# Layer 0's one-hot compares: the row of column numbers in PSUM as fp32 instead of in SBUF as bf16

**Trace summary.** One profiled execution on the slowest core, in us unless ns is written; L12 is line 12 of the kernel. 1 busy time (PEld: TensorE's weight loads), 2 busy tenths in 40 slices (PEclk: granted clock), 3 DMA queues, 4 the chain that ended last, 5 costly groups with the idle time before them and its releaser, 6 DMA issues.

```text
span 12854.3 us, 138414 instructions
## 1 busy us (share of the span) xinstructions
PE 7050.3 (55%) x26735; PEld 5559.8 (43%) x26735; DVE 5492.7 (43%) x13723; ACT 1285.2 (10%) x4110; POOL 9654.6 (75%) x9989
## 2 busy tenths in 40 slices
PE   5444444444444533333333333347777777777777
PEld 4444444444444533333333333335555555555555
DVE  6555555555555333333333333343333333333332
ACT  1000000000000000000000000011111111111111
POOL 5777777777777677777777777767777777777777
PEclk5555555555555555555555555555555555555555
DMA  3333333333333333333333333343333333333333
GB/s 112 88 88 88 89 88 88 88 89 88 88 88 89 105 92 92 92 92 92 92 92 92 92 92 92 92 106 87 87 86 86 87 86 87 86 86 86 87 86 93
DMA packets 980878, 1162.54 MB, mean 90 GB/s; under 512 B 504975, under 2 KB 752753, under 8 KB 980603
## 3 DMA queue, kind: packets, MB, share of 16 engines
q0 software_dynamic: 319200, 490.93, 19.9%
q1 hardware_dynamic: 661546, 671.36, 15.5%
q10 hardware_dynamic: 112, 0.04, 0.0%
HBM read 651.86 MB, written 509.46 MB: 90 GB/s over the span
## 4 chain that ended last, share of the span: by engine, by line
POOL 44%; issue 33%; DMA 12%; DVE 11%; POOLq 1%; PE 0%; DVEq 0%; ACT 0%; ACTq 0%; SPq 0%
POOL rows_ring L453 42%; DMA rows_ring<-table,src_ring 11%; DVE state_ring L979 7%; DVE rows_ring L964 3%; POOL agg L488 2%; POOLq L263 1%; DVE act_t L858 0%; PE bank L543 0%; DVEq L963 0%; PE bank L518 0%; DMA agg<-running,row_ring 0%; DMA resid<-in_x 0%; POOLq L451 0%; DMA fix_vals<-running,fix_row 0%; DMA running<-fix_vals,fix_row 0%
## 5 line engine op out<-in xcount | busy, mean ns | idle before, releaser
L453 POOL DMA_INDIRECT rows_ring<-table,src_ring x9675 | 9337.0, 965 | 3046.2 <-issue 2792.6
L598 PE MATMUL bank<-w_edge_sb,attr_ring 32*128 32x96 f32 x12900 | 3150.6, 427 | 2460.6 <-DMA attr_ring<-in_ea 2459.5
L964 DVE TENSOR_TENSOR rows_ring<-bank,rows_ring 128x480 f32<-128x480 f32 x1935 | 1272.4, 658 | 6556.3 <-DMA rows_ring<-table,src_ring 6533.8
L598 PEld LDWEIGHTS bank<-w_edge_sb,attr_ring 32*128 32x128 f32 x12900 | 2842.9, 324 | 2703.4 <-issue 2612.7
L979 DVE SCALAR_TENSOR_TENSOR state_ring<-state_ring,keep_ring,rows_ring 128x96 f32<-128x96 f32 x9675 | 3113.6, 322 | 445.3 <-DVE rows_ring L964 126.5
L616 PE MATMUL bank<-attr_ring,w_h_sb 18*96 18x512 f32 x1290 | 1297.7, 1107 | 929.6 <-DMA attr_ring<-in_ea 927.4
L606 PE MATMUL bank<-lo_hot,hi_hot 128*98 128x128 bf16 x3225 | 496.6, 319 | 2181.7 <-DVE hi_hot L958 2181.7
L629 PE MATMUL bank<-w_e_sb,hid_ring 97*128 97x96 f32 x6450 | 1579.4, 432 | 0.0
L629 PEld LDWEIGHTS bank<-w_e_sb,hid_ring 97*128 97x128 f32 x6450 | 1423.8, 329 | 178.7 <-issue 178.7
L606 PEld LDWEIGHTS bank<-lo_hot,hi_hot 128*98 128x98 bf16 x3225 | 360.5, 194 | 2337.3 <-DVE hi_hot L958 2337.1
L761 ACT ACTIVATE keep_ring<-keep_mul,far_below 128x5 f32 (+1 forms) x1290 | 385.7, 299 | 7788.5 <-DVE state_ring L979 7788.0
(11 more groups left out here) (101 smaller groups left out, 1077.5 us busy)
## 6 DMA issues: line engine op xcount, KB each, us to landing
running<-state_ring SPq DMA_DIRECT2D x1935, 240.0 KB, 2.0
rows_ring<-table,src_ring POOLq DMA_INDIRECT x9675, 2.6
attr_ring<-in_ea SPq DMA_DIRECT2D x1290, 80.0 KB, 2.2
src_ring<-in_src SPq DMA_DIRECT2D x1935, 2.5 KB, 1.7
attr_ring<-in_ea SPq DMA_DIRECT2D x645, 45.0 KB
feat_dram<-feat_t SPq DMA_DIRECT2D x42, 336.0 KB, 3.7
prev_t<-feat_dram SPq DMA_DIRECT2D x42, 336.0 KB, 3.5
table<-store SPq DMA_DIRECT2D x28, 336.0 KB, 2.4
```

The lines of the kernel that those rows point to most:

```text
L453: pool.indirect_dma_start(rows_ring[:, r, c, :], None, table[k][:, :], bass.IndirectOffsetOnAxis(ap=src_ring[:, r, c:c + 1], axis=0),).the ...
L598: last = nc.tensor.matmul(term[r][:, c * D:c * D + D], attr_ring[0:DE0, r, c * P:c * P + P], w[:, :], start=True, stop=True)
L964: v.tensor_tensor(flat(rows_ring[:, r]), term[r][:, 0:BD], flat(rows_ring[:, r]), join).then_inc(combined[k], 1)
```

**Starting point.**

| | before |
|---|---|
| time, median of 3 runs | 12868.99 us (12863.92 to 12872.89) |
| span of the profiled execution | 12854.3 us |
| GpSimd (POOL) busy | 9654.6 us, 75% |
| TensorE (PE) busy | 7050.3 us, 55% |
| VectorE (DVE) busy | 5492.7 us, 43% |
| ScalarE (ACT) busy | 1285.2 us, 10% |
| DMA, mean over the span | 90 GB/s |
| chain that ended last, by engine | POOL 44%, issue 33%, DMA 12%, DVE 11% |
| chain that ended last, largest line | POOL gathers (L453) 42% |

**Computes.**

```python
def _egnn_conv(x, src, dst, edge_attr, W_msg, W_edge, W_root, b):   # twice
    msg = x[src] @ W_msg + edge_attr @ W_edge
    agg = jax.ops.segment_max(msg, dst, num_segments=x.shape[0])
    agg = jnp.where(jnp.isneginf(agg), 0.0, agg)
    return agg + x @ W_root + b
...
h = jax.nn.relu(edge_attr @ W1.T + b1)                               # third round
w = h @ W2.T + b2
agg = jax.ops.segment_sum(w * x[src], dst, num_segments=x.shape[0])
return jax.nn.relu(x @ Ws.T + bs + agg @ Wn.T + bn)
```

**Modification.** The row of column numbers is copied from int32 to an fp32 row in columns 128 to 255 of PSUM bank 6 instead of to a bf16 row in SBUF. Column 0 of that bank takes a small product after layer 0's edge stage; nothing else of the bank is used before that. The digits' ring becomes fp32. The one-hot rows stay bf16 in SBUF.

```diff
-        digit_ring = sb("digit_ring", [P, RING, 2, SB], BF16)
+        digit_ring = sb("digit_ring", [P, RING, 2, SB])
...
-        iota_b = sb("iota_b", [P, P], BF16)
...
+        iota_ps = bank[6][:, P:2 * P]
...
-                v.tensor_copy(iota_b[:, :], iota_i[:, :])
+                v.tensor_copy(iota_ps, iota_i[:, :])
...
                             v.tensor_tensor(lo_hot[:, r], digit_ring[:, r, 0, :, None].to_broadcast([P, SB, P]),
-                                            iota_b[:, None, :].to_broadcast([P, SB, P]), ALU.is_equal)
+                                            iota_ps[:, None, :].to_broadcast([P, SB, P]), ALU.is_equal)
                             v.tensor_tensor(hi_hot[:, r], digit_ring[:, r, 1, :, None].to_broadcast([P, SB, HI]),
-                                            iota_b[:, None, 0:HI].to_broadcast([P, SB, HI]), ALU.is_equal
+                                            iota_ps[:, None, 0:HI].to_broadcast([P, SB, HI]), ALU.is_equal
                                             ).then_inc(s_hot, 1)
```

**Estimate beforehand.** GpSimd's back-to-back gathers were taken to bound layer 0's edge stage. 52 ns times 3225 gathers is 168 us, so 12869 - 168 = 12701 us; the forecast was 12703 us, range 12685 to 12775.

**Effect.** Faster: a run takes 1.3% less time than it did.

The kernel with the change took 12693.86 us, median of 4 runs (12690.25 to 12695.24), against 12869.56 us before, median of 4 (12863.92 to 12872.89). The ratio is 0.9865, with a 95% interval of 0.9853 to 0.9877: faster by 176 us, or 1.35%. The profiled execution has a span of 12693.5 us, against 12854.3 us before: 160.8 us less.

A forecast was written before the change was run, and what follows sets the result against it.

The forecast's parts named there:

- The mechanism: Layer 0's edge stage: a compare with both inputs in SBUF holds up the start of GpSimd's gather, 52 ns per gather.
- each term of the sum: Layer 0's edge stage: 52 ns times 3225 gathers is 168 us, taken from 12869 us; nothing else on GpSimd's path moves.
- one reading beside the sum: Layer 0's edge stage: a gather that starts among the short fp32 state updates takes 0.94 us.
- A part of the delay: Layer 0's gathers: some delay may stay, from compares' writes or more starts in state updates; a third left gives 12757 us.
- The slower way: Layer 0: delay not bound to the second SBUF input, fp32 doubles compares and the 168 us; about 13037 us, chance slower 0.03.

**Why the prediction was right.**

The forecast was 12703 us, with a range of 12685 to 12775, from 168 us of gain less a little; the measured time is 12693.86 us, 176 us under the 12869.56 us before. The mechanism held, and so did each term of the sum; one reading beside the sum was too smooth.

**What sets the pace.** The forecast took GpSimd, which issues five gathers per batch back to back, as what bounds layer 0's edge stage. That held: GpSimd's busy time fell by 160.4 us and the profiled span by 160.8 us.

**The main cause.** In each batch VectorE runs two compares, a low one over 128 columns and a high one over 98. A compare with both inputs in SBUF held up every gather that started 0.1 us or more after its own start, to the end of the compare less 0.13 us. With the row of column numbers in PSUM the compare holds up none. Before the change, gathers that started within a low or a high compare took 1.491 and 1.113 us on average, after it 0.942 and 0.941, and together these meetings had cost 51.8 ns per gather, or 167 us over layer 0's 3225. It is the place and not the type: with the row as fp32 in SBUF the kernel took 12857.79 us, as slow as the one before (12859.30 us in the same set of runs), and with bf16 digits against the row in PSUM 12690.83 us. And it is not VectorE's load: the same two compares added to layer 1 made the kernel 12822.92 us with the row in SBUF, and 12696.10 us with it in PSUM.

The Trainium skill, page "SBUF — State Buffer", section "SBUF: two separate sides", says that a VectorE operation with two SBUF inputs takes a port pair that it shares with GpSimd, against a GpSimd operation that reads SBUF, and that whichever starts second blocks. The trace agrees for the gather that starts second (1.50 us instead of 0.94). For the other order it shows a much shorter block: in layer 0 before the change (500 to 4000 us), low compares that started up to 0.02 us after a gather took 0.837 us on average (84 of them), and those that started 0.04 to 0.14 us after one took 0.818 (68); with the row in PSUM both took 0.814. So a gather that starts first held the compare up by some 0.02 us, not for its own 0.94 us. That a port is what the two meet on is the Trainium skill's account; the runs show only that the place of the second input decides.

**The size.** The forecast took the ceiling, layer 0's 52 ns per gather over layer 1's, times 3225: 168 us. The gathers' busy time fell by 161.1 us in the traces (9337.0 to 9175.9); the medians say 176 us against the first set of runs of the kernel before, and against the second set (12859.30 us) the nearly identical kernel with bf16 digits is 168 us faster. The kernel before varies from 12848.78 to 12875.07 us between runs, so these runs do not tell 161, 168 and 176 us apart.

**What the compares cost.** The forecast put a compare from PSUM at about the old length, by the add that already read PSUM. The low and the high compare measured 816 and 658 ns, after 825 and 660. VectorE still waits 2.3 us per batch for gathered rows (1310.9 us over 558 batches).

**What was forecast to stay.** A part of the delay was allowed for, in case it came from what the compares write, or gathers met the state updates more often. Neither happened: the compares still write to SBUF and delay nothing, and gathers that start among the state updates are 485 of 1596, after 483 of 1533. One reading was too smooth, without a price: the forecast took the state updates (VectorE's running maximum, five short steps per batch), whose inputs lie in SBUF too, as free for gathers, from one of 0.94 us. They cost 5 ns per gather (0.958 us on average, at most 1.04), before as after.

**The slower way.** The forecast's way to 13037 us was a delay that is not bound to the second SBUF input, and compares twice as long in fp32. The same figures refute both: no delay with the row in PSUM, and no longer compare.

**What to carry to other kernels.**

When GpSimd issues indirect DMAs back to back, look at which VectorE operation is running at the instant each of them starts: if long ones with both inputs in SBUF stretch them, VectorE need not be busy (43% here), nor need those operations be on the chain of waits, to cost time. Moving one constant input to a free corner of a PSUM bank took the delay away here without a longer operation (816 ns after 825); a change of type alone did nothing (12857.79 us with the row as fp32 in SBUF). The sign in the profile was one group of the same instruction with a different mean in two stages, 1000 and 948 ns: the difference times the 3225 gathers, 168 us, was the whole gain.

**What the runs showed that was not expected.**

What counts is which of the two starts first, and by how much; how long they overlap does not matter. A gather that starts 0.02 us before a compare takes 0.94 us, while one that starts 0.14 us into it takes 1.50 us. Three gathers started less than 0.02 us into a compare (in layer 1, with the compares added there and the row in SBUF): they took 0.944 us, and those compares 0.862 us on average instead of 0.818. Between a low compare and the high one that follows it at once, a waiting gather gets through: the one of 1.50 us started with 0.68 us of the low compare left and was late by 0.56 us, and did not wait for the high one.

The state updates, which have two inputs in SBUF but take 0.32 us each, show both sides of the same meeting. In layer 0 after the change (500 to 4000 us), gathers that started 0.10 to 0.16 us into an update took 1.005 us on average and the update kept its 0.319 us (196 cases); where the gather started 0.04 to 0.08 us into the update, the gather took its 0.94 us and the update 0.350 us (114 cases); from 0.20 us on neither was longer. On the gathers this comes to about 5 ns each, and no run tried to remove it.
